# Idle matmuls on a tile of ones instead of the identity, and fewer of them

### What is the reference?

```python
x = x + attention(layernorm(x), w_qkv, w_out)   # q, k, v = x @ w_qkv; softmax(q k^T / 8, causal) v; @ w_out
x = x + ffn(layernorm(x), ...)                  # LN, ternary w1 (128->512), gelu, LN, ternary w2 (512->128)
```

### What does the change do?

`ones` is filled by VectorE as its first instruction, with a semaphore of its own, and no longer by GpSimd. The idle products multiply `ones` by `ones` instead of the identity by itself. Nine stand ahead of the transposes, without a wait between them (six and four before, with a wait for the first VectorE step on x between), and one behind them instead of two. The wait for the identity moves behind the nine.

```diff
@@ semaphores
+        ones_ready = sem("ones_ready")
@@
-        WARM = (6, 4, 2)
+        WARM = (9, 1)
@@ block.gpsimd
             nc.gpsimd.memset(mask[:], 0.0)
-            nc.gpsimd.memset(ones[:], 1.0)
             nc.gpsimd.memset(gT[:, :, :, P:P + 1], 1.0)
@@ block.vector
         def _(dve):
+            nc.vector.memset(ones[:], 1.0).then_inc(ones_ready, 1)
 
             dve.wait_ge(x_loaded, 16)
@@ block.tensor
                 for _ in range(n):
-                    nc.tensor.matmul(bank[1][:, 0:P], ident[:], ident[:], start=True, stop=True)
-
+                    nc.tensor.matmul(bank[1][:, 0:P], ones[:], ones[:], start=True, stop=True)
+
+            pe.wait_ge(ones_ready, 1)
+            keep_warm(WARM[0])
             pe.wait_ge(consts, 1)
-            keep_warm(WARM[0])
-            pe.wait_ge(ln1_step, 1)
-            keep_warm(WARM[1])
             for j in range(QT):
                 pe.wait_ge(x_normed, j + 1)
                 nc.tensor.transpose(ps_xT[j], xn[:, j], ident[:]).then_inc(xT_made, 1)
-            keep_warm(WARM[2])
+            keep_warm(WARM[1])
             project_first_qk()
```

### Where does the old version spend its time?

The page is one execution under the profiler, slowest core; times in us unless marked ns, Lnnn a source line. Parts: engine busy times, 40 slices in busy tenths (PEclk is TensorE's granted clock), DMA queues, the critical chain, the costliest instruction groups (busy, mean ns, idle before and its releaser), DMA issues.

```text
span 49.5 us, 1216 instructions; the slowest of 8 cores (48.7 to 49.5 us)
## 1 busy us (share of the span) xinstructions
PE 43.7 (88%) x384; PEld 38.1 (77%) x384; DVE 35.5 (72%) x148; ACT 30.7 (62%) x101; POOL 26.5 (53%) x42
## 2 busy tenths in 40 slices
PE   0899999596999999999999999999999999999500
PEld 0899894284858998687999898989888896999300
DVE  0053967379999999999497997988984744856620
ACT  3600550727994979799999999999089107171000
POOL 4705330140499956297807987660999994040400
PEclk9999999999999999999999999999999999999998
DMA  0494799999300000000000000000000000000101
GB/s 0 112 205 98 163 293 316 285 336 337 136 2 0 0 0 13 7 0 7 0 0 0 0 13 0 0 0 0 0 0 0 13 0 0 0 0 0 53 1 52
DMA packets 1573, 3.02 MB, mean 61 GB/s; under 512 B 160, under 2 KB 1056, under 8 KB 1568
## 3 DMA queue, kind: packets, MB, share of 16 engines
q1 hardware_dynamic: 1568, 2.96, 20.6%
HBM read 2.83 MB, written 0.13 MB: 60 GB/s over the span
## 4 chain that ended last, share of the span: by engine, by line
PE 69%; DMA 14%; DVE 4%; SPq 3%; issue 3%; ACT 3%; DVEq 0%
DMA w_sb<-w_qkv 14%; PE bank L770 12%; PE bank L785 12%; PE bank L759 10%; PE bank L806 8%; PE bank L836 4%; PE bank L846 4%; PE bank L830 4%; PE bank L745 3%; PE bank L736 2%; PE bank L737 2%; PE bank L738 2%; PE bank L746 2%; PE bank L747 2%; SPq L226 2%
## 5 line engine op out<-in xcount | busy, mean ns | idle before, releaser
L273 POOL TENSOR_TENSOR probs<-probs,inv_total 128x512 f32<-128x512 f32 (+1 forms) x16 | 13.6, 865 | 9.2 <-DVE inv_total L520 9.1
L368 ACT ACTIVATE probs<-probs,neg_max 128x256 f32<-128x256 f32 (+1 forms) x32 | 14.3, 453 | 1.5 <-DVE neg_max L513 1.5
L513 DVE CUSTOM_DVE_ANT_0 probs<-bank,mask 128x256 f32<-128x256 f32 (+1 forms) x32 | 9.8, 348 | 0.7 <-PE bank L759 0.6
L770 PE MATMUL bank<-ident,probs 128*128 128x128 f32 x48 | 7.5, 279 | 0.0
L759 PE MATMUL bank<-qk 64*128 64x256 f32 (+1 forms) x64 | 6.6, 340 | 0.2 <-DVE qk L504 0.2
L770 PEld LDWEIGHTS bank<-ident,probs 128*128 128x128 f32 x48 | 5.4, 141 | 1.3 <-issue 0.5
L368 ACT ACTIVATION_READ_ACCUMULATOR probs<-probs,neg_max 128x1 f32 x32 | 6.3, 196 | 0.0
L785 PE MATMUL bank<-probsT,v_sb 128*64 128x128 f32 x96 | 6.1, 277 | 0.0
L852 PE MATMUL bank<-ident 128*128 128x128 f32 x24 | 4.7, 370 | 1.4 <-POOL ident L240 1.4
L340 ACT ACTIVATE w_hi<-w_sb 128x128 fp32r<-128x128 f32 (+2 forms) x8 | 2.9, 407 | 4.9 <-DMA w_sb<-w_qkv 4.9
L759 PEld LDWEIGHTS bank<-qk 64*128 64x128 f32 x64 | 4.6, 186 | 1.6 <-DVE qk L504 0.6
(11 more groups left out here) (92 smaller groups left out, 81.3 us busy)
## 6 DMA issues: line engine op xcount, KB each, us to landing
w_sb<-w_qkv SPq DMA_DIRECT2D x1, 768.0 KB, 8.4
wo_sb<-w_out SPq DMA_DIRECT2D x1, 512.0 KB, 9.4
wf_sb<-w_ffn SPq DMA_DIRECT2D x1, 512.0 KB, 10.2
w_sb<-w_qkv SPq DMA_DIRECT2D x2, 192.0 KB, 4.0
w_sb<-w_qkv SPq DMA_DIRECT2D x1, 384.0 KB, 6.7
x_sb<-x SPq DMA_DIRECT2D x1, 128.0 KB, 2.1
out<-y SPq DMA_DIRECT2D x2, 64.0 KB, 1.7
col_sb<-columns SPq DMA_DIRECT2D x1, 71.0 KB, 9.4
```

The lines of the kernel that those rows point to most:

```text
L273: nc.gpsimd.tensor_tensor(p_, p_, inv_total[:, s].unsqueeze(2).to_broadcast([P, 2, keys(s)]), ALU.mult).then_inc(probs_ready, 1)
L368: nc.scalar.activation(p_, p_, ACT.Exp, bias=neg_max[:, s, h:h + 1], scale=-1.0, accum_out=total[:, s, h:h + 1]).then_inc(exp_done, 1)
L513: nc.vector.tensor_tensor_reduce(out=probs[:, s, h, 0:k], in0=ps_score[s][h], in1=mask[:, 2 * P - k:], scale=1.0, scalar=MASKED, op0=ALU.a ...
L770: last = nc.tensor.transpose(ps_T[c][:, o:o + P], probs[:, s, h, kt * P:(kt + 1) * P], ident[:])
```

### What were the times without the change?

| What | Value |
|---|---|
| Time, median of 3 runs | 51.65 us (lowest 51.57) |
| Profiled execution's own time | 51.56 us |
| Its span, core 7 (slowest) | 49.5 us |
| Spans of all cores | 48.7 to 49.5 us |
| PE busy | 43.7 us (88%) |
| DVE busy | 35.5 us (72%) |
| L852 (idle products), PE | 24 matmul records, 4.7 us, 370 ns each |
| Granted clock, cores 0 to 7 | 0.996 to 1.000 |

### What was predicted before the run?

The prediction took the weight transfer to bound the slowest core, 7, and the idle products four others, so the slowest would gain almost nothing; 0.15 us taken off for jitter in which core is slowest gave 51.65 to 51.5 us, range 51.1 to 52.0.

### Did it help?

Slower: a run takes 1.2% more time than it did.

The changed kernel takes 52.25 us (median of 4 runs, 52.15 to 52.43) against 51.69 us before (median of 4: 51.57, 51.65, 51.72 and one of 56.94 us). The ratio is 1.012, with a 95% interval of 1.0081 to 1.0159: slower, clear of the noise though by less than 2%, and above the range of the prediction.

What follows compares the result with a forecast made beforehand.

Steps and rivals of the forecast that it cites:

- the way to the slower side: TensorE's fast clock arrives later on some core; projection and score passes lose 2.4 us, 52.7 us; slower by over 2% 0.06.
- The early start: First idle product waits for a VectorE memset ending near 1.0 us, not GpSimd's select; TensorE starts about 0.35 us sooner.
- The gain of the cores that are not late: Cores 0, 3, 5 and 6 start projections about 0.75 us sooner, gaining up to their own weights' landing.
- The bound of the slowest core: Core 7's first maximum waits for w_qkv, landing at 8.96 us, not for idle products; slowest core gains almost nothing.

### Why was the prediction wrong?

**The main cause.** Nine idle products ahead and one behind are two too few. With them about one core in five (22 of 112 over 14 runs) ended late, at 50.0 us or more, against 8 of 352 in the kernel before, with ten and two. Of the seven late cores of the profiled executions six had TensorE's clock low until about 10 or 11 us, and on the seventh it had risen and fell back after 8 us. On each of the six the twelve projection passes of the first two pairs came every 0.21 us instead of every 0.12 us, 12 x 0.09 = 1.1 us more. Eight of the 22 were of this second form by their mean granted clock (0.966 or 0.967). The time is that of the slowest of eight cores. If one core in five is late by itself, 1 - 0.8^8 = 0.83 of the runs have one; measured were 13 of 14. With ten and two in the changed kernel, everything else kept, ten runs had a median of 51.75 us, and ten runs with nine and one 52.44 us; the kernel before beside them took 51.82 and 51.81 us.

**The step that failed: the way to the slower side taken as a rare accident.** The prediction named the mechanism (the fast clock arriving later on some core) and gave it 52.7 us, but only a chance of 0.06 to slower by over 2%, and ended the range at 52.0 us. Two things were missed. First, the trace before already showed four of eight cores (0, 3, 5 and 6) with slow passes until between 6.5 and 7.0 us: TensorE's queue never ran dry there from 1.45 us on. After the change every core has an idle stretch ahead of the transposes or behind them, the longest of a core 0.26 to 0.82 us, and the two late cores were the only two whose passes behind the transposes were still slow. Second, a chance per core must be raised to a chance per run of eight cores. The size was also off: it was 2.4 us lost, with eight score passes in it, less 0.75 us won and some slack. On core 1 after, a late one, the twelve projection passes cost 1.1 us and the score passes nothing, since its chain of waits goes from the last projection over VectorE's copy to the first maximum; and almost nothing was won. Its first maximum started at 11.56 us, against 10.61 us on average on the six cores that were not late.

The Trainium skill, "TensorE: Matmul & The Clock Gate", Part 1, says that the point of the rise isn't tied to the kernel's start and moves from run to run. The traces agree: before the change TensorE started at 1.45 us on every core, and its passes turned fast near 4.8 us on core 7, but near 7.0 us on core 5 of the same execution; and core 0 of the changed kernel turned fast near 4.5 us in one execution and near 6.8 us in another.

**The early start was right.** The first idle product was expected 0.35 us sooner, behind a memset on VectorE that ends near 1.0 us, and the queue to be empty near 5.2 us. After the change that memset ends at 1.05 us, TensorE starts at 1.10 us instead of 1.45 us on every core, and on a core with slow passes the nine products end at 1.10 + 4.21 = 5.31 us.

**The gain of the cores that are not late was mis-sized.** On the cores bound by the idle products the projections were to start 0.75 us sooner, and the cores to gain up to their own weights' landing. By the timelines projections started 0.11 us sooner on core 0 (6.88 to 6.77 us), 0.45 us on core 5 (7.00 to 6.55 us) and 0.85 us on core 6 (7.03 to 6.18 us), and on average none of it came through (first maxima at 10.51, 10.43 and 10.72 us after, at 10.54, 10.69 and 10.54 us before): after the change the chain of waits to the first maximum runs through the weight transfer on all eight cores. On core 6 the second pair's projections then waited 0.72 us for their weights, until 7.88 us. On core 0 the wait is in VectorE's order: the low part of the first q weights stands ahead of the copies of x's transposes, and it waits for the weights. VectorE's timeline on core 0 after:

```profile
6.02 0.29 DVE L478 SCALAR_TENSOR_TENSOR w_lo<-w_sb,w_hi 128x128 fp32r<-128x128 f32 x1 [0.68 <-ACT w_hi L340]
6.23 0.48 DVE L489 CAST xT_hi<-bank 128x128 fp32r<-128x128 f32 x2
```

TensorE had passed the transposes at 5.7 us, and VectorE picked them up at 6.23 us. So transposes that are through before the first weights have landed brought nothing there, and the six cores that were not late started their first maximum at 10.61 us on average, against 10.60 us for the eight before.

**The bound of the slowest core held where it applied.** It was said that the weight transfer binds core 7 and that the slowest core gains almost nothing. After the change the chain of core 7 still runs through that transfer, with its first maximum at 10.67 us and its end at 49.2 us. But in the runs with a late core the slowest core was another.

**What stays open.** The runs tell the number of products apart, not which of the two stretches matters more: one product put back behind gave 51.77 us, one put back ahead 51.66 us. With the old tile, the old start at 1.45 us and nine and one products the median was 52.45 us with 9 late cores of 80; whether that share is really below 22 of 112 isn't settled, and that kernel also kept the wait for VectorE's first step on x between its idle products. An idle stretch doesn't make a core late by itself either: in one execution with nine and two products, cores that idled for 0.57 and 0.93 us ahead of the transposes ended at 49.5 and 49.1 us, and another that idled for 0.93 us at 50.6 us. What sets off the second form, the fall of a clock that had risen, is open too. Three products behind, or eleven ahead, weren't tried.

### What carries over to other kernels?

Idle products that bring TensorE's clock up are not sized by when the real work can start, but by the core on which the clock rises last: look at every core of the trace for the place where the distance of the passes halves, and keep the queue filled beyond it. That is what the counts here suggest; which number of products is enough wasn't sought. A chance of one in five per core is nearly a certainty for the slowest of eight. And before counting an earlier operation as a gain, look at what stands ahead of its reader in the reader's own order.

### What did the runs show of the hardware that wasn't expected?

- The column of the granted clock doesn't show a clock that has not risen yet. With nine and one products of the identity, core 3 had 1.00 in every stretch from 1 to 13 us, while its projections came every 0.21 us up to 9.63 us. In the first 13 us of the eight profiled executions the column fell below 1.00 on one core only, to 0.50 (the 1.2 GHz level), and that core had been fast and fell back; its passes came every 0.21 us then too. The distance between passes is the safer reading.
- A core can lose the high clock again: in a run of the changed kernel, core 5 idled for 1.17 us before 7.32 us, ran the first pair's six projection passes fast, and was at 0.50 from 9.5 to 11 us. The pause alone doesn't explain it: with ten and one products core 1 idled for 1.23 us before 7.29 us and kept the fast passes. Eight of the 15 late cores in ten runs of the changed kernel had a mean granted clock of 0.966 or 0.967 as that core had, which is taken as the mark of this form; all seven late cores in the four runs before those had 1.000.
- Once the first maximum has started, the rest of the kernel is nearly rigid: 38.4 to 38.8 us to the end on all 64 cores of the eight profiled executions, late or not.
